# The copy of the turned probabilities in the third attention, split between ScalarE and VectorE

## The edit

ScalarE copies bank 4 only. VectorE copies bank 5, two steps later in its own order of work than the scaling of the same group, and signals a new semaphore. TensorE waits for both semaphores before it overwrites the banks and before it multiplies with the values.

```diff
@@ ScalarE, attention, evacuate
                         if g >= 3:
                             actv.wait_ge(sem["pv_done"], PAIRS * n + (g - 3) // 2 + 1)
-                        actv.activation(probsT[g % 3], ps[:, 4:6, :], ACT.Copy).then_inc(sem["probsT_sb"], 1)
+                        actv.activation(probsT[g % 3][:, 0, :], ps[:, 4, :], ACT.Copy).then_inc(sem["probsT_sb"], 1)
@@ VectorE, attention, evacuate
                             dve.wait_ge(sem["pv_done"], PAIRS * n + (g - 3) // 2 + 1)
+                        if n == 2:
+                            dve.tensor_copy(probsT[g % 3][:, 1, :], ps[:, 5, :]).then_inc(sem["probsT_half"], 1)
+                            return
@@ VectorE, attention, the loop
-                    for g in range(GROUPS + 1):
+                    for g in range(GROUPS + (2 if n == 2 else 1)):
                         if n == 2:
                             if g < GROUPS:
                                 scale(g)
-                            if g >= 1:
+                            if 1 <= g <= GROUPS:
                                 maxima(g - 1)
+                            if g >= 2:
+                                evacuate(g - 2)
@@ TensorE, turn_probs
                             pe.wait_ge(sem["probsT_sb"], GROUPS * n + g)
+                            if n == 2:
+                                pe.wait_ge(sem["probsT_half"], g)
@@ TensorE, values
                         pe.wait_ge(sem["probsT_sb"], GROUPS * n + 2 * p + 2)
+                        if n == 2:
+                            pe.wait_ge(sem["probsT_half"], 2 * p + 2)
```

More of the change, by code:

```diff
@@ L78 @@
     q_ps k_ps v_ps q_sb k_sb k_first_sb v_zeroed v_sb v_late_sb scores_ps scaled_ready masked_ready
-    max_ready probs_ready probsT_ps probsT_sb pv_done
+    max_ready probs_ready probsT_ps probsT_sb probsT_half pv_done
     inverse_ready oT_ready res_ps   (attention; res_ps: what is added to the residual rows)
```

## The computation

```python
def _L1_xattn_ref(query, key, value, mask, script_mask, Wq, bq, Wk, bk, Wv, bv, Wo, bo):
    ...
    q = (query @ Wq.T + bq).reshape(b, s, NH, HD).transpose(0, 2, 1, 3)
    k = (key @ Wk.T + bk).reshape(b, s, NH, HD).transpose(0, 2, 1, 3)
    v = (value @ Wv.T + bv).reshape(b, s, NH, HD).transpose(0, 2, 1, 3)
    scores = jnp.einsum('bhqd,bhkd->bhqk', q, k) / jnp.sqrt(jnp.float32(HD))
    scores = scores * script_mask[:, None, :, :]
    scores = jnp.where(mask == 0, -jnp.inf, scores)
    attn = jax.nn.softmax(scores, axis=-1)
    out = jnp.einsum('bhqk,bhkd->bhqd', attn, v)
    ...
    return out @ Wo.T + bo
```

## Baseline

| what | before |
|---|---|
| median of 3 runs | 2859.96 us (2859.48 to 2860.77) |
| the profiled execution | 2860.91 us, its span 2859.1 us |
| busy over the span: PE, DVE, ACT, POOL | 85%, 64%, 62%, 37% |
| third attention of the first turn, 551 to 616 us: busy PE, DVE, ACT, POOL | 47.47, 41.27, 48.11, 37.66 us of 65.00 |
| granted TensorE clock in that stretch | 0.84 |

### Profiler output for the unedited kernel

The page is one execution under the profiler, slowest core; times in us unless marked ns, Lnnn a source line. Parts: engine busy times, 40 slices in busy tenths (PEclk is TensorE's granted clock), DMA queues, the critical chain, the costliest instruction groups (busy, mean ns, idle before and its releaser), DMA issues.

```text
span 2859.1 us, 38541 instructions
## 1 busy us (share of the span) xinstructions
PE 2422.2 (85%) x14522; PEld 1327.3 (46%) x14522; DVE 1844.1 (64%) x2493; ACT 1765.5 (62%) x3461; POOL 1051.8 (37%) x813
## 2 busy tenths in 40 slices
PE   4888898889887798988988779898898877989889
PEld 2553545552454354554245435355425543545542
DVE  4575969653457696965345769696534576969643
ACT  2444969568344495956834459595673445959557
POOL 0001838533100192942410019294250002929415
PEclk9999998999899999999989989999998998989999
DMA  6000101003100010100400001010040000101003
GB/s 190 8 1 15 38 23 38 15 8 107 31 8 1 15 45 15 45 8 8 122 17 8 1 16 45 15 45 8 8 122 9 1 1 16 45 16 45 8 23 108
DMA packets 45860, 93.02 MB, mean 33 GB/s; under 512 B 9687, under 2 KB 27486, under 8 KB 45662
## 3 DMA queue, kind: packets, MB, share of 16 engines
q1 hardware_dynamic: 43486, 88.30, 9.9%
q10 hardware_dynamic: 2176, 2.10, 0.2%
HBM read 86.97 MB, written 3.41 MB: 32 GB/s over the span
## 4 chain that ended last, share of the span: by engine, by line
PE 54%; DVE 19%; issue 10%; ACT 10%; POOL 6%; DMA 1%; SPq 0%; DVEq 0%; POOLq 0%; ACTq 0%
PE ps L1474 16%; PE ps L1468 8%; POOL region L496 5%; ACT region L583 4%; PE ps L1290 4%; PE ps L1307 4%; PE ps L1203 4%; DVE region L870 3%; PE ps L1322 3%; PE ps L1190 3%; DVE region L1028 2%; PE ps L1195 2%; PE ps L1231 2%; DVE stats L818 2%; PE ps L1419 1%
## 5 line engine op out<-in xcount | busy, mean ns | idle before, releaser
L453 POOL TENSOR_TENSOR rstd<-var_eps,minus_half 128x2 f32<-128x2 f32 x72 | 53.1, 738 | 1099.9 <-DVE var_eps L829 973.5
L481 POOL TENSOR_TENSOR region<-region 128x512 f32<-128x512 f32 x256 | 327.2, 1287 | 239.6 <-DVE region L1077 233.1
L681 ACT ACTIVATE region<-region,small 128x510 f32<-128x510 f32 x512 | 368.5, 720 | 43.9 <-DVE region L1077 16.5
L1468 PEld LDWEIGHTS ps<-ident,region 128*128 128x128 f32 x1920 | 246.8, 145 | 290.7 <-issue 224.1
L583 ACT ACTIVATE region<-ps,region 128x256 f32<-128x256 f32 (+1 forms) x512 | 222.0, 446 | 198.9 <-DVE region L870 198.9
L689 ACT ACTIVATE region<-region 128x512 f32<-128x512 f32 x480 | 337.1, 707 | 0.3
L1077 DVE TENSOR_TENSOR_SCAN region<-region,ps 128x512 f32<-128x512 f32 x256 | 312.5, 1221 | 24.4 <-ACT region L681 6.3
L1468 PE MATMUL ps<-ident,region 128*128 128x128 f32 x1920 | 296.0, 279 | 37.8 <-ACT region L689 37.8
L723 ACT ACTIVATE region<-ps,small 128x1024 f32<-128x1024 f32 x256 | 271.3, 1111 | 58.9 <-PE ps L1506 58.9
L1307 PE MATMUL ps<-ident,region 128*128 128x128 f32 x1408 | 213.5, 298 | 110.4 <-ACT region L583 60.8
L1474 PE MATMUL ps<-region,ident 128*128 128x512 f32 x512 | 268.7, 610 | 0.0
(11 more groups left out here) (218 smaller groups left out, 4397.3 us busy)
## 6 DMA issues: line engine op xcount, KB each, us to landing
region<-c_dram SPq DMA_DIRECT2D x64, 512.0 KB, 3.7
region<-gates_dram SPq DMA_DIRECT2D x256, 128.0 KB, 2.8
ctx_in<-in_ctx SPq DMA_DIRECT2D x8, 256.0 KB, 3.2
x_in<-in_x SPq DMA_DIRECT2D x8, 256.0 KB, 2.9
w_in<-in_inT SPq DMA_DIRECT2D x2, 1024.0 KB, 6.7
mask_in<-in_mask SPq DMA_DIRECT2D x8, 256.0 KB, 2.8
side<-in_side SPq DMA_DIRECT2D x8, 256.0 KB, 2.7
out<-x ACTq DMA_DIRECT2D x8, 256.0 KB, 2.2
```

Source lines behind the costliest of these rows:

```text
L481: pool.tensor_tensor(h_of[p % HB], h_of[p % HB], c_bc[n // NC % 2][:, n % NC, :], ALU.mult)\
L681: actv.activation(dA[:, p % 2, :].rearrange("p (g t) -> p g t", g=PAIR)[:, :, 1:], delta[:, m, :].rearrange("p (g t) -> p g t", g=PAIR)[:, ...
L1468: ins = pe.transpose(ps[:, BU_BANK + q % 4, of(0, tt)], buT[n % 2][:, tt, m * P:(m + 1) * P], ident[:])
```

## Timing with the edit

Run time stayed within half a per cent, up by 0.42%.

The changed kernel takes 2872.72 us (median of 20 runs, 2865.63 to 2878.89), against 2859.76 us for the kernel before (20 runs). The ratio is 1.0042, with a 95% interval of 1.0032 to 1.0051: 9 to 15 us slower.

A forecast was written before the change was run, and what follows sets the result against it. VectorE was taken to become the bound: steady block 2 us longer, last block 0.7 us, earlier groups 1 us, end minus 0.6 us. About 3.2 us a turn, 13 us for four, gives 2873 us, range 2859 to 2885.

The forecast's parts named there:

- VectorE as the bound by its work: Third attention, steady block of four groups: VectorE needs about 13.7 us, more than the present 12.43 us.
- The durations of 1.21 and 1.22 us: VectorE's maximum and scaling in each group, summed with a 0.68 us copy to 3.11 us a group.
- the spread of the inverse row sums: VectorE, once in four groups after the reciprocal: counted at about 1.03 us.
- The wait as a second cost: VectorE's in-order copy, 3.35 us after the maximum against 3.11 us of work: 0.25 us waiting in three of four groups.
- ScalarE as the pace before: Third attention before the change: groups advance at ScalarE's pace, busy 11.69 of 12.43 us in a steady block.
- The last block and the end: Each turn: 0.7 us for the last block, minus 0.6 us at the end, where two copies run side by side.
- The first groups: Groups before the steady block in each turn: counted at 1 us more.
- The strongest way to the other side: VectorE's idle time takes the copies in; ScalarE's shorter chain gains 19 us, ending at 2841 us; chance of faster 0.12.

## Review

### Why the prediction was right in its sum, and where its steps were not

**The main cause.** The kernel is slower, 2872.72 us against 2859.76, because VectorE's new copy makes it wait in program order for a chain that begins with VectorE's own maximum. Maximum, four exponentials, ScalarE's half copy of the group before, transposes, VectorE's copy, next scaling, maximum: the ring is passed once for two groups and takes 6.7 us (VectorE's copies of two groups that stand two apart started at 580.57 and 587.31), so 3.4 us a group, against 3.11 us before (12.43 for four). Two passages, and 0.5 us once in four groups for the inverse row sums, make the 13.96 us that four groups now take. With the same amount of copying on VectorE, but from a bank that is ready (the second half of the turned probabilities then stays uncopied), the kernel took 2848.0 us: taking the wait away moved it by 25 us, from 13 slower than the kernel before to 10 faster (2857.9 us in the runs beside it). With the wait kept and ScalarE's copy put back to its old length, it took 2886.3 us.

**VectorE as the bound by its work.** The prediction's first step counted 13.7 us of VectorE's work in a block of four groups, more than the 12.43 us that the block took, and held that this sets the pace. This step failed. The work is 12.24 us, and with the wait gone the block took 12.28 us, less than before; there VectorE's work does fill the block, but at 12.3 us. Two terms were too large. The durations of 1.21 and 1.22 us were added up, but successive instructions of VectorE start before the one ahead is written down as ended: the scaling that started at 584.27 is listed with 1.22 us, and the next maximum starts at 585.40, 1.13 us later. The Trainium skill says as much (Perfetto Trace Analysis, section Optimizing Scalar/DVE Operations: part of the profiled latency overlaps with the next instruction), and this trace agrees. And the spread of the inverse row sums, counted at 1.03 us from the mean before, took 0.29 to 0.42 us in all 16 places of the changed kernel's trace; before, it took 1.27 to 1.30 us in 12 of 16, under a GpSimd instruction (last section).

**The wait as a second cost.** The prediction saw that the copy waits in order for exponentials and transposes, and put its copy at 3.35 us after the maximum, with 0.25 us of waiting in three of four groups, 0.75 us a block. The mechanism was right and the size was not: the copy starts 3.79 us after the maximum, since ScalarE copies the group before, 0.57 us, only after its exponentials, and the transposes wait for that; this copy was missing from the chain. The idle time before the copy is 1.7 us a block. What was named second is the whole of the loss in the steady block.

**ScalarE as the pace before.** The prediction took ScalarE's 11.69 us of 12.43 as the bound. With ScalarE's copy halved and no copy on VectorE, ScalarE was spared 0.43 us a group, and a block of four groups took 12.01 us: 0.42 us less, not 1.7 us. The kernel took 2846.7 us, 11 us less. ScalarE's work paced the stage only by a small margin.

**The last block and the end.** 0.7 us a turn was counted for the last block, the four groups after the steady ones, and a gain of 0.6 us at the end. Measured: 14.0 us became 16.6 to 16.7 (2.7 more), and the end went from 13.5 to 13.6 us. The granted clock of TensorE in that last block is 0.88 before and 0.69 after, in all four turns; its two levels are 1.2 and 2.4 GHz, and eight transposes that take 1.06 us at the higher level took 1.97 us at the lower (granted clock 0.50 from 596.0 to 604.8 us after). So 1.1 us of the 2.7 is beyond what the steady block lost. In the block ahead of the fall TensorE was busy for 10.35 of 13.96 us after, and 10.11 of 12.43 before. That the longer waits bring the fall about was not tested; with ScalarE's copy shortened and no copy on VectorE, the clock stood at 0.87 in this block in two turns and at 1.00 in the other two. The first groups were counted at 1 us and lost 1.3 (12.1 to 12.7 us and 15.3 to 16.0 us).

**The sum.** Four groups in the steady stretch were forecast at 14.5 us and took 13.96 us. That is near only because two errors cancel: VectorE's work was put 1.5 us too high and the wait 1 us too low. For the stage 3.2 us a turn was forecast, and 5.6 us was measured: 22 us in four turns, not 13. The forecast of 2873 us hit the median because the rest of the kernel was 10.6 us shorter in the trace after. The prediction has no term for that, so the hit is luck. The change does not touch that part, and 3.7 of the 10.6 us fall before the first changed instruction runs: the first attention of the first turn ended at 104.8 us in the trace before, at 101.1 after, and between 101.2 and 106.6 in the other four traces. In the third turn the first attention took 79.1 us before and 75.9 after, at granted clocks of 0.87 and 0.91, and the convolution MLP 55.5 and 53.4 us, both at 0.94. In the traces of all five changed kernels this rest is 3 to 11 us shorter than in the one trace before. Why is open; no run isolated it.

**The strongest way to the other side** was that VectorE's idle time takes the copy in, ending at 2841 us. Without the wait this is what happens, though with a smaller gain, at 2848.0 us. It was not excluded by VectorE's capacity, as the prediction argued, but by the copy's place in the order.

### What to carry to other kernels

Before work is moved to an engine with idle time, ask what that work waits for, and whether the chain behind it starts at the same engine: if it does, an in-order queue closes a ring, and the idle time is not there to be used. Measure a candidate ring by its sum of durations over the number of groups that it spans, and hold it against the busy time of the busiest engine; the larger one is the first guess at the pace (here 13.96 us for four groups against 12.24 us). Moving an instruction one step later in the order can open the ring, but a single buffer may then hand the wait to the producer, as it did here (12.86 us a block instead of 13.96 at the same granted clock, with TensorE waiting 2.4 us).

### What the runs showed of the hardware

The same VectorE copy of 128x256 elements, the spread into `xn`, took 1.27 us in one place and 0.29 us in another, with the same shape and the same kind of input. In the kernel before it started at 576.13 during GpSimd's mask addition (574.89 to 577.26) and ended just after it; in the changed kernel it started at 588.19, in a gap of GpSimd (587.94 to 589.70). From the kernel before, and then from the changed one:

```profile
574.89 2.37 POOL L489 TENSOR_TENSOR region<-region,mask_in 128x1024 f32<-128x1024 f32 x1 [1.84 <-DVE region L879]
...
576.13 1.27 DVE L892 COPY xn<-region 128x256 f32<-128x256 f32 x1
```

```profile
587.92 0.24 DVE L894 RECIPROCAL region<-region 128x16 f32<-128x16 f32 x1
...
588.19 0.29 DVE L895 COPY xn<-region 128x256 f32<-128x256 f32 x1
```

All six traces hold 96 such copies. The 56 that start during a mask addition take 0.33 to 1.30 us, and every one ends 0.14 to 0.16 us after that addition; the 40 that start in a gap of GpSimd take 0.29 to 0.30 us. So the GpSimd instruction holds the copy up until it ends, here for about 1 us. The Trainium skill describes this (SBUF — State Buffer, section Terms: VectorE and GpSimd share a pair of ports that one of them holds for a whole instruction, while the other is blocked), and these times agree with it. No run here was made to test it.
